# Summing four output tiles of the last chunk in jobs of four y tiles, one job a slot

**Profile.** One profiled execution on the slowest core, in us unless ns is written; L12 is line 12 of the kernel. 1 busy time (PEld: TensorE's weight loads), 2 busy tenths in 40 slices (PEclk: granted clock), 3 DMA queues, 4 the chain that ended last, 5 costly groups with the idle time before them and its releaser, 6 DMA issues.

```text
span 2392.6 us, 19758 instructions
## 1 busy us (share of the span) xinstructions
PE 2230.6 (93%) x5404; PEld 983.5 (41%) x5404; DVE 2097.2 (88%) x2547; ACT 1296.9 (54%) x2306; POOL 2004.6 (84%) x870
## 2 busy tenths in 40 slices
PE   8999999999999899999999899999997699898999
PEld 5553444444443344444443344444443233333344
DVE  4424899999998999999999999999999999999971
ACT  5655466556655655566556655565556444444520
POOL 0004799999998999999999999999999999999960
PEclk9999999999999999999999999999998799999999
DMA  4436233323336633333337532333224522222234
GB/s 163 161 122 245 71 112 106 102 77 112 97 105 227 228 121 105 120 121 128 102 106 253 217 128 104 122 120 120 100 81 165 200 73 67 67 66 74 76 129 155
DMA packets 142973, 301.85 MB, mean 126 GB/s; under 512 B 14288, under 2 KB 45264, under 8 KB 138768
## 3 DMA queue, kind: packets, MB, share of 16 engines
q1 hardware_dynamic: 142864, 300.59, 37.0%
HBM read 228.97 MB, written 71.43 MB: 126 GB/s over the span
## 4 chain that ended last, share of the span: by engine, by line
DVE 34%; PE 21%; POOL 20%; issue 12%; ACT 11%; DMA 1%; DVEq 0%; SPq 0%; ACTq 0%; POOLq 0%
POOL hb L1365 13%; DVE hb L1219 11%; DVE da L1219 10%; POOL hb L1377 7%; PE ps L586 6%; DVE ps L1248 6%; ACT da L979 5%; PE ps L686 4%; DVE hb L1236 3%; PE da L586 2%; PE ps L727 2%; PE ps L667 2%; DVE xc L1188 1%; PE ps L548 1%; PE da L727 1%
## 5 line engine op out<-in xcount | busy, mean ns | idle before, releaser
L1365 POOL TENSOR_TENSOR hb<-dtu,bb 128x1024 f32<-128x1024 f32 x512 | 1194.7, 2361 | 37.3 <-DVE dtu L1204 37.3
L979 ACT ACTIVATE da<-ndt,aex 128x512 f32<-128x512 f32 x1024 | 682.4, 686 | 864.0 <-DVE hb L1236 604.1
L1377 POOL TENSOR_TENSOR hb<-hb,cb 128x1024 f32<-128x1024 f32 x352 | 829.9, 2361 | 97.7 <-ACT states L986 73.8
L686 PE MATMUL ps<-hb,idt 128*128 128x512 f32 x1024 | 486.5, 611 | 73.8 <-DVE hb L1236 37.4
L1219 DVE TENSOR_TENSOR_SCAN hb<-da,hb 128x512 f32<-128x512 f32 x384 | 454.4, 1210 | 28.0 <-ACT da L979 23.4
L1219 DVE TENSOR_TENSOR_SCAN hb<-da,states,hb 128x512 f32<-128x512 f32 x320 | 392.3, 1268 | 15.2 <-ACT da L979 14.4
L727 PE MATMUL ps<-yb,wo 128*128 128x512 f32 x858 | 382.8, 596 | 12.9 <-DVE xo L1273 12.9
L1248 DVE TENSOR_TENSOR ps<-ps,hb 128x512 f32<-128x512 f32 x512 | 348.1, 680 | 38.0 <-PE ps L686 28.9
L586 PE MATMUL ps<-xn,wg 128*128 128x512 f32 x768 | 342.4, 595 | 6.9 <-ACT fo L910 6.9
L586 PE MATMUL ps<-xn,wx 128*128 128x512 f32 x768 | 337.7, 592 | 0.0
L686 PEld LDWEIGHTS ps<-hb,idt 128*128 128x128 f32 x1024 | 189.8, 192 | 349.3 <-issue 202.2
(11 more groups left out here) (138 smaller groups left out, 1745.3 us busy)
## 6 DMA issues: line engine op xcount, KB each, us to landing
wx<-w_in SPq DMA_DIRECT2D x64, 512.0 KB, 4.1
wo<-w_o SPq DMA_DIRECT2D x58, 512.0 KB, 3.6
wg<-w_g SPq DMA_DIRECT2D x48, 512.0 KB, 3.6
u_d<-uo SPq DMA_DIRECT2D x64, 256.0 KB, 2.0
ui<-u_d SPq DMA_DIRECT2D x64, 256.0 KB, 3.2
bb<-bc_d SPq DMA_DIRECT2D x16, 1024.0 KB, 8.3
cb<-bc_d SPq DMA_DIRECT2D x16, 1024.0 KB, 6.3
sgi<-sg_d SPq DMA_DIRECT2D x64, 256.0 KB, 3.6
```

The lines of the kernel that those rows point to most:

```text
L686: ins = mm(p_y, idt[:], hb[:, q, n, :], start=(q == 0 and n == 0), stop=(q == PE_U[c] - 1 and n == U - 1))
L979: f(da[:, n, :], ndt[:, gs % 2, :], ACT.Exp, scale=aex[:, gs % 2, k:k + 1]).then_inc(act_da, 1)
L1365: nc.gpsimd.tensor_tensor(hb[:, q], w, bb[:, q * U:(q + 1) * U, :], ALU.mult).then_inc(pool_b, 1)
L1377: nc.gpsimd.tensor_tensor(hb[:, q], hb[:, q], cb[:, q * U:(q + 1) * U, :], ALU.mult).then_inc(pool_c, 1)
```

**Timings so far.**

- time, median of 3 runs: 2396.47 us (2391.56 to 2397.45)
- the profiled execution: time, span: 2394.66 us, 2392.6 us
- PE busy: 2230.6 us, 93% of the span
- DVE busy: 2097.2 us, 88%
- POOL busy: 2004.6 us, 84%
- ACT busy: 1296.9 us, 54%
- chain that ended last, shares: DVE 34%, PE 21%, POOL 20%, issue 12%, ACT 11%

**Task.**

```python
xn = layernorm(x)
x_, gate = split(xn @ W_in.T)                  # 2048 channels each
u = silu(causal_conv4(x_))
ts, B, C = rms-normed split of (u @ W_x.T)     # 64, 16, 16
dt = softplus(ts @ W_dt.T + b_dt)
state = state * exp(dt * A) + (dt * u) * B     # step by step over the tokens, 16 states a channel
y = (sum over states of state * C + u * D) * silu(gate)
s = y @ W_out.T
g = silu(feed-forward of xn with a routed low-rank part)
out = x + s * g
```

**Modification.** Four of the five whole output tiles are summed in jobs. A job is one output tile times four y tiles, so there are sixteen; twelve (JOBS) are put one to a slot, from the fifth slot of the last chunk (JOB0) on, behind the sums of q = 4 (in the last slot ahead of q = 2). They sum in the bank `p_z`, which otherwise holds a slot's projection for dt; ScalarE copies the sum to SBUF (`park`, into `wx`), and the next job of the same tile starts by adding the parked sum with an identity matmul. The last four jobs run behind the fifth tile (`ONE`), which is still made whole, in four banks that are free then. Each y tile of the last chunk is also copied by DMA into `xn1`, the jobs' weights are loaded into a free part of `wg`, and the x and gate tiles of the last eight outputs are loaded into `bb`, each with its place, ahead of use; `rest` writes there, and the stores come from there.

```diff
-TICKS = OLAG + 2 * (NC * OT - ACC)
+PARK = 4
+JY = 4
+ONE = LAST + ACC
 TAIL = LAG + XT
+JOB0 = XT - MT + JY
+JOBS = XT - JOB0
+def n_yq(m):
+    return JY * (m // JY // 2) + m % JY + 1
...
-        tail_banks = (p_z, p_s0, ps[5], ps[6], p_y, p_z)
+        park_banks = (p_s0, ps[5], ps[6], p_y)
+        def parked(k):
+            return wx[:, k // 2, k % 2 * T:(k % 2 + 1) * T]
+        def job_weights(n):
+            return wg[:, n % 2, ACC * P:(ACC + JY) * P]
+        def x_tail(no):
+            return bb[:, no - LAST, :]
+        def g_tail(no):
+            return bb[:, OT + no - LAST, :]
...
 SyncE
+            def load_j(n):
+                a = n // PARK * JY
+                if n > 1:
+                    sp.wait_ge(pe_j, n - 1)
+                sp.dma_start(job_weights(n), w_o[ACC + 1 + n % PARK, :, a * P:(a + JY) * P]).then_inc(ld_j[n % 2], 16)
+            def keep_y(m):
+                if m >= 2 * JY:
+                    sp.wait_ge(pe_j, PARK * (m // JY - 1))
+                sp.dma_start(xn1[:, m % (2 * JY), :], sgi[:, m % 2, :]).then_inc(ld_q[m // JY % 2], 16)
...
+                if gs == JOB0 - 1:
+                    load_j(0)
+                    load_j(1)
+                if gs > JOB0:
+                    load_j(gs - JOB0 + 1)
+                if t == TAIL - 1:
+                    sp.wait_ge(pool_b, NU * XT)
+                    sp.wait_ge(st_g, 16 * n_f_of(NC - 1, OT - 1))
+                    for o in range(LAST, NC * OT):
+                        sp.dma_start(x_tail(o), xt[o // OT, o % OT]).then_inc(ld_t[o - LAST], 16)
+                        sp.dma_start(g_tail(o), g_d[o // OT, o % OT]).then_inc(ld_t[o - LAST], 16)
+            store_out(LAST - 1)
+            load_j(JOBS + 1)
+            for o in range(LAST, ONE + 1):
+                store_out(o)
+            for k in range(PARK):
+                if k + 2 < PARK:
+                    load_j(JOBS + k + 2)
+                store_out(ONE + 1 + k)
...
 TensorE, z_of
+                if gs > JOB0 + 1:
+                    pe.wait_ge(act_pk, gs - JOB0 - 1)
...
+            def job(n):
+                g, k = n // PARK, n % PARK
+                bank = p_z if n < JOBS else park_banks[k]
+                pe.wait_ge(ld_j[n % 2], 16 * (n // 2 + 1))
+                if n < JOBS:
+                    pe.wait_ge(ld_q[g % 2], 16 * n_yq(JY * (g + 1) - 1))
+                    pe.wait_ge(dve_dt, min(JOB0 + n + 2, XT))
+                    pe.wait_ge(act_nd, min(JOB0 + n + 2, XT))
+                else:
+                    pe.wait_ge(ld_q[g % 2], 16 * n_yq(MT - 2))
+                    pe.wait_ge(dve_y, XT)
+                    pe.wait_ge(dve_m, n_mult(XT - 1, NU - 1, U - 1))
+                    pe.wait_ge(dve_o, LAST)
+                if g > 0:
+                    pe.wait_ge(act_pk, n - PARK + 1)
+                    mm(bank, idt[:], parked(k), start=True, stop=False)
+                for i in range(JY):
+                    m = JY * g + i
+                    y = xn1[:, m % (2 * JY), :] if m < MT - 1 else sgi[:, m % 2, :]
+                    ins = mm(bank, job_weights(n)[:, i * P:(i + 1) * P], y, start=(g == 0 and i == 0), stop=(i == JY - 1))
+                ins.then_inc(pe_j, 1)
...
                     quarter(no, 2 * j + 1)
+                    if t == TAIL - 1:
+                        job(JOBS - 1)
                     for q in range(2, NU):
                         if t == TAIL - 1 and q == NU - 2:
                             quarter(LAST, 0)
                         sums(gs, q)
-                else:
-                    if t > TAIL:
-                        quarter(no, 2 * j)
-                    if t == TAIL + 1:
-                        accumulate(MT - 1)
-                    quarter(no, 2 * j + 1)
+                        if q == 4 and JOB0 <= gs < XT - 1:
+                            job(gs - JOB0)
+            for r in (1, 2):
+                quarter(LAST, r)
+            accumulate(MT - 1)
+            quarter(LAST, 3)
+            for k in range(PARK):
+                job(JOBS + k)
...
 ScalarE
+            def park(n):
+                act.wait_ge(pe_j, n + 1)
+                nc.scalar.copy(parked(n % PARK), p_z).then_inc(act_pk, 1)
...
                 exps(gs, 4)
                 save(gs, 3)
+                if gs == XT - 1:
+                    park(JOBS - 1)
...
                 exps(gs, 7)
                 save(gs, 6)
+                if JOB0 <= gs < XT - 1:
+                    park(gs - JOB0)
```

More of the change, by code:

```diff
@@ L121, in n_wf @@
     return (t - MT) // 2 + 1
-def tail_out(t):
-    k = t - TAIL
-    return LAST + min(k, max(ACC + 1, ACC + k // 2))
+def n_yq(m):
+    return JY * (m // JY // 2) + m % JY + 1
 def adds(gs, q):
@@ L203, in build @@
         acc_banks = (ps[0], p_s1, p_ss)
-        tail_banks = (p_z, p_s0, ps[5], ps[6], p_y, p_z)
+        park_banks = (p_s0, ps[5], ps[6], p_y)
         def p_o(no):
-            if LAST <= no < LAST + ACC:
-                return acc_banks[no - LAST]
-            return tail_banks[no - LAST - ACC] if no >= LAST else p_s0
+            if no < LAST:
+                return p_s0
+            return (*acc_banks, p_z, *park_banks)[no - LAST]
+        def parked(k):
[6 more added lines that the diff above has]
+            return bb[:, OT + no - LAST, :]
         def p_x(t):
@@ L258, in build @@
         ld_y = [sem("ld_y0"), sem("ld_y1")]
+        ld_j = [sem("ld_j0"), sem("ld_j1")]
+        ld_q = [sem("ld_q0"), sem("ld_q1")]
+        ld_t = [sem(f"ld_t{k}") for k in range(OT)]
         ld_b = [sem(f"ld_b{n}") for n in range(PB)]
@@ L279, in build @@
         pe_o, pe_ac, dve_po, dve_o = sem("pe_o"), sem("pe_ac"), sem("dve_po"), sem("dve_o")
+        pe_j, act_pk = sem("pe_j"), sem("act_pk")
         block = ctx.enter_context(nc.Block())
@@ L376, in store_out @@
                 sp.wait_ge(dve_o, no + 1)
-                sp.dma_start(out[no // OT, no % OT], xo[:]).then_inc(st_o, 16)
+                sp.dma_start(out[no // OT, no % OT], xo[:] if no < LAST else x_tail(no)).then_inc(st_o, 16)
             def ln_store(t):
@@ L388, in _ @@
                 ln_load(t + LN)
-            for t in range(TICKS):
+            for t in range(TAIL):
                 gs, no, j = t - LAG, (t - OLAG) // 2, (t - OLAG) % 2
@@ L404, in _ @@
                     sp.dma_start(y_d[(gs - 1) // MT, (gs - 1) % MT], sgi[:, (gs - 1) % 2, :]).then_inc(st_y, 16)
-                if OLAG < t <= TAIL and j == 0:
+                    if gs - 1 >= XT - MT:
+                        keep_y((gs - 1) % MT)
+                if OLAG < t and j == 0:
                     store_out(no - 1)
@@ L424, in _ @@
                     if gs - 2 >= XT - MT:
-                        sp.wait_ge(pe_ac, gs - 1 - XT + MT)
+                        m = (gs - 2) % MT
+                        sp.wait_ge(pe_ac, m + 1)
+                        sp.wait_ge(ld_q[m // JY % 2], 16 * n_yq(m))
                     load_gate(gs)
@@ L701, in quarter @@
             def quarter(i, r):
-                no = i if i < LAST else i + ACC
-                bank = p_o(no)
+                bank = p_o(i if i < LAST else ONE)
                 if r % 2 == 0:
@@ L709, in quarter @@
                 if r == 0:
-                    if no == 0:
+                    if i == 0:
                         pe.wait_ge(act_sg0, MT)
[L712 to L722, removed]
+                    elif i < LAST:
+                        pe.wait_ge(dve_o, i)
                     else:
-                        pe.wait_ge(dve_o, LAST + ACC + 1)
+                        pe.wait_ge(act_pk, JOBS)
                 for k in range(MT // 4 * r, MT // 4 * (r + 1)):
@@ L813, in _ @@
                     sums(gs, 2)
-                elif t < TAIL:
+                else:
                     if t < TAIL - 1:
@@ L1265, in rest @@
                 bank = p_o(no)
-                if LAST <= no < LAST + ACC:
+                gate, to = (go[:], xo[:]) if no < LAST else (g_tail(no), x_tail(no))
+                if LAST <= no < ONE:
                     dve.wait_ge(pe_ac, MT)
-                else:
-                    dve.wait_ge(pe_o, 2 * (no if no < LAST else no - ACC) + 2)
-                dve.wait_ge(ld_r, 32 * (no + 1))
-                v.tensor_tensor(bank, bank, go[:], ALU.mult).then_inc(dve_po, 1)
+                elif no <= ONE:
+                    dve.wait_ge(pe_o, 2 * min(no, LAST) + 2)
+                else:
+                    dve.wait_ge(pe_j, JOBS + no - ONE)
+                if no < LAST:
+                    dve.wait_ge(ld_r, 32 * (no + 1))
+                else:
+                    dve.wait_ge(ld_t[no - LAST], 32)
+                v.tensor_tensor(bank, bank, gate, ALU.mult).then_inc(dve_po, 1)
                 dve.wait_ge(dve_po, no + 1)
-                v.tensor_tensor(xo[:], bank, xo[:], ALU.add).then_inc(dve_o, 1)
+                v.tensor_tensor(to, bank, to, ALU.add).then_inc(dve_o, 1)
             ln_stats(0)
```

**Effect.** Faster: a run takes 1.3% less time than it did.

| | before | after |
|---|---|---|
| time, median | 2396.14 us (2391.56 to 2397.45, 4 runs) | 2366.0 us (2363.41 to 2366.7, 4 runs) |
| the profiled execution's span | 2392.6 us | 2364.8 us |
| PE busy | 2230.6 us, 93% | 2233.9 us, 94% |
| DVE, POOL, ACT busy | 88%, 84%, 54% | 89%, 85%, 55% |

The ratio is 0.9874, with a 95% interval from 0.9859 to 0.9888: 30.1 us faster, where 26.5 us were forecast.

A forecast was written before the change was run, and what follows sets the result against it. TensorE alone was taken to set the end after the last y tile, with VectorE and GpSimd as full as TensorE in the slots; 2396.5 - 37.8 + 11.3 = 2370 us, range 2359 to 2387 us.

The forecast's parts named there:

- 37.8 us off the end: After the last y tile, TensorE alone: 20 matmuls in place of 64, 44 fewer at 0.859 us, 37.8 us saved.
- Eleven slots grow by 8.5 us in all: Last chunk's slots: a job fills TensorE's wait before the last sums, overrunning about 0.2 us in four, 1.1 us in seven.
- The last slot grows by 2.8 us: Last slot of the last chunk: TensorE is almost full already, so the job runs over by an estimated 2.8 us.
- The copies to SBUF are hidden: Slots with jobs: the copies fall on ScalarE, busy half of a slot (13.5 us), and should be hidden.
- The loads ahead cost a us at most: At the end: gate and x tiles are loaded ahead and add at most a us or so.
- The rival, each slot growing by its whole job (2407 us): Slots: jobs delay sums and engines without slack; 48 us come back, 2407 us; chance of slower by over 0.3%: 0.05.

**Why the prediction was right, and where its terms were off.**

The main cause of the measured 30.1 us: behind the last slot, where TensorE works alone, the change leaves 35 matmuls where there were 79, and most of the 48 products that it moves run in slots in which TensorE had as much time to spare. The stretch from the last sums to the end fell from 71.98 to 34.14 us, and the slots with jobs grew by 6.8 us in all. With 44 matmuls put back at the end and all else kept, the kernel took 2401.1 us and was slower than before; with 44 matmuls taken out of the slots instead, it gained only about 5 us more.

- **37.8 us off the end**, for 44 matmuls fewer there. Right: the count of matmuls times 0.859 us, and 37.84 us in the traces. As long as every other engine's work is hidden behind TensorE there, count times pace agrees with the trace within 0.04 us.
- **Eleven slots grow by 8.5 us in all** (0.2 us in four, 1.1 us in seven). Mis-sized: 1.3 us. The prediction read TensorE's spare time as a slot's length less its busy time, some 3 us, and found the longer jobs of 4.3 us not to fit. But a row of matmuls is drawn longer than the pace at which matmuls start: the last record of a row lasts 0.59 us where the next could have started after 0.43 (a job's identity matmul is drawn 1.02 us long in the timeline and takes 0.86 us of the chain), and matmuls at the low clock look like work. By count, the eleven slots of the kernel before held 11 x 28 matmuls, 264.6 of 308.62 us, which leaves 44.0 us; the eleven jobs need 51 matmuls, 43.8 us. They fit, with nothing over. The Trainium skill, page "Trainium Kernel Development and Optimization", section "Performance Expectations", warns that matmul busy time is a bad measure of how close a kernel is to its limit, because matmuls are pipelined. The trace agrees: busy time says 276.35 us where the count says 264.6.
- **The slots are full after that.** With the products in the slots done twice, a slot took 30.90 or 31.76 us, the length of its 36 or 37 matmuls, and the kernel 2401.2 us. The first 44 us of matmuls in the eleven slots cost 1.3 us; the next 37.8 us cost 36.7.
- **The last slot grows by 2.8 us.** Mis-sized: 5.5 us. The prediction let the job's five matmuls, 4.3 us, use up TensorE's idle time there and added nothing else. TensorE's wait ahead of the slot's first sums did shrink by 1.2 us, but a new pause of 1.56 us came ahead of its last sums. Together that makes 4.7 us; the other 0.9 us stay open. TensorE's waits in the last slot, the first line from the kernel before, the others from the changed kernel (idle before and its releaser in brackets):

```profile
2297.14 1.98 PE L686 MATMUL ps<-hb,idt 128*128 128x512 f32 x4 [1.47 <-POOL hb L1377]
...
2300.99 1.99 PE L735 MATMUL ps<-hb,idt 128*128 128x512 f32 x4 [0.27 <-POOL hb L1458]
...
2328.63 1.98 PE L735 MATMUL ps<-hb,idt 128*128 128x512 f32 x4 [1.56 <-DVE hb L1311]
```

  By the traces the new pause comes from the order of ScalarE's stream, where the copy of the job's sum stands ahead of the decays for q = 5 to 7: ScalarE waited 8.42 us for the job, VectorE 6.83 us for ScalarE, and TensorE in the end 1.56 us for VectorE. With a job of a single matmul the slot was still 2.8 us longer than before, with the same pause of 1.56 us; so the pause does not hang on the length of the job. ScalarE's line and VectorE's in the changed kernel:

```profile
2315.03 0.59 ACT L1058 COPY wx<-ps 128x512 f32<-128x512 f32 x1 [8.42 <-PE ps L790]
```

```profile
2316.24 2.47 DVE L1294 TENSOR_TENSOR_SCAN da<-da,states,hb 128x512 f32<-128x512 f32 x2 [6.83 <-ACT da L1046]
```

  Copying that sum a little later in ScalarE's stream was not tried; the pause of 1.56 us bounds what it could bring.
- **The copies to SBUF are hidden.** Right in the other slots: ScalarE's busy time rose from 148.43 to 155.96 us over eleven slots that grew by 1.3 us.
- **The loads ahead cost a us at most.** True, and it missed what they do. With the x and gate tiles loaded one after the other again the kernel took 2392.8 us, 27 us more: a round of store, load, gate and add takes 6.8 us a tile, and was hidden only while a tile took 13.7 us of matmuls. Put alone into the kernel before, the loads ahead changed nothing (2394.9 against 2395.5 us). The prediction counted only what TensorE would need and took it for granted that nothing slower stood behind it. That it came true there is luck: the loads ahead were in the change, but the prediction gave them no part in the gain, and without them the time lies outside its range.
- **The rival, each slot growing by its whole job (2407 us).** It fell with the run in which the jobs in the slots were cut to one matmul each: had every matmul there delayed its slot, 37.8 us would have come back and the time been 2328 us; it was 2360.2.

The two wrong sizes, 7.2 us too much in the eleven slots and 2.7 us too little in the last one, come to 4.5 us; the distance between the gain forecast, 26.5 us, and the one measured, 30.1, is 3.6 us. That the two errors partly cancel is luck as well.

**What to carry to other kernels.**

Work moved out of a tail that one engine sets alone is free only as far as that engine has time to spare elsewhere: for TensorE, count the matmuls of the stretch and multiply by the pace of an unbroken row (here 0.859 us), and do not subtract its busy time. Before a tail is shortened, look for the next slower round beneath it (here store, load and two VectorE operations on one buffer, 6.8 us a tile under 13.7 us of matmuls); here it took 27 of the 30 us of the gain where it was not broken up in the same change. A copy that waits for an engine which lags holds up all that stands behind it in the copying engine's stream; to put it behind the work that other engines wait for is the next thing to try, and was not tried here.

**What the runs showed of the hardware.**

TensorE's clock may have given a little back. In the kernel before, TensorE waited 2.90 us ahead of the last sums of every other slot, and behind some of these waits, not all, its matmuls ran at the low level, 1.2 GHz: four records took 3.19 us in one case and 1.98 us, the full 2.4 GHz, in another. Two lines of the PE timeline of the kernel before:

```profile
2093.58 3.19 PE L686 MATMUL ps<-hb,idt 128*128 128x512 f32 x4 [2.90 <-DVE hb L1236]
...
2150.23 1.98 PE L686 MATMUL ps<-hb,idt 128*128 128x512 f32 x4 [2.90 <-DVE hb L1236]
```

The slot that holds the first was 29.18 us long, at a granted clock of 0.96; its neighbours of the same kind took 28.52 us at 1.00. With the jobs in that place the clock was 1.00 in each of the eleven slots. By the lengths of its slots this is worth an estimated 1.4 us over the eleven (two of them at 29.2 us where the others of their kind took 28.5); no run tests it apart from the jobs.

The sixteen loads ahead moved 4 MB in some 17 us, most of it in the last slot, which shows 243 GB/s, and VectorE's scans beside them took 2.47 us a pair, as they had in the slots before: in this stretch the DMA engines did not slow VectorE's scans.
